# The routing branch's second product on four quadrants of the array, with image 0's transpositions moved

**Trace summary.** How to read it: one execution, slowest core, us unless ns; L and a number is a source line. 1 busy time by engine, 2 the same in 40 slices (tenths; PEclk the granted TensorE clock), 3 DMA queues, 4 the chain that set the end, 5 groups by cost and what they waited for, 6 DMA issues and landing times.

```text
span 266.5 us, 6842 instructions
## 1 busy us (share of the span) xinstructions
PE 245.8 (92%) x2185; PEld 189.2 (71%) x2185; DVE 195.1 (73%) x542; ACT 160.6 (60%) x376; POOL 110.1 (41%) x198
## 2 busy tenths in 40 slices
PE   0678799999999998999999999999999999999993
PEld 0678665454544455786888888998888888888873
DVE  3998999935919534798498997876768768678672
ACT  2024586456764746664658768667576675775741
POOL 2423332200000001345357467565675656747682
PEclk9999999999999999999999999999999999999998
DMA  7999100000000000000001001001010010000101
GB/s 215 356 320 364 52 2 2 1 4 0 2 2 0 0 2 0 1 25 22 20 20 41 20 22 42 20 22 39 22 39 20 20 39 20 28 31 20 39 23 58
DMA packets 9482, 13.18 MB, mean 49 GB/s; under 512 B 732, under 2 KB 8924, under 8 KB 9332
## 3 DMA queue, kind: packets, MB, share of 16 engines
q1 hardware_dynamic: 9428, 12.80, 14.8%
q10 hardware_dynamic: 32, 0.08, 0.2%
HBM read 8.69 MB, written 4.19 MB: 48 GB/s over the span
## 4 chain that ended last, share of the span: by engine, by line
PE 66%; DVE 13%; issue 9%; POOL 5%; ACT 3%; DMA 3%; SPq 0%; POOLq 0%; ACTq 0%; DVEq 0%
PE bank L1149 19%; PE bank L1287 9%; PE bank L1297 7%; PE bank L1243 7%; PE bank L1230 5%; PE bank L1304 4%; PE bank L1059 4%; DMA x_all<-in_x 3%; PE bank L1262 2%; PE bank L1159 2%; POOL prod L412 2%; PE bank L1203 2%; PE bank L1089 1%; DVE qt L983 1%; DVE stats L701 1%
## 5 line engine op out<-in xcount | busy, mean ns | idle before, releaser
L411 POOL TENSOR_TENSOR prod<-t_re,t_im 128x256 f32<-128x256 f32 x32 | 23.3, 730 | 58.0 <-DVE t_re L976 57.1
L957 DVE TENSOR_SCALAR xp<-sq_v,later_sb 128x512 f32<-128x512 f32 x32 | 17.6, 550 | 34.5 <-ACT sq_v L573 34.3
L1149 PE MATMUL bank<-z_all,split_h 128*64 128x450 f16 (+2 forms) x320 | 37.4, 374 | 1.3 <-ACT z_all L489 1.3
L1287 PE MATMUL bank<-later_sb,prod 128*128 128x128 f32 x256 | 36.5, 286 | 1.2 <-POOL prod L412 1.1
L421 POOL TENSOR_TENSOR waves<-folded 128x128 f32<-128x128 f32 x31 | 14.1, 456 | 51.3 <-DVE eo L964 51.2
L1287 PEld LDWEIGHTS bank<-later_sb,prod 128*128 128x128 f32 x256 | 31.1, 192 | 5.3 <-POOL prod L412 3.8
L1243 PE MATMUL bank<-later_sb,eo 128*128 128x128 f32 x256 | 34.0, 276 | 0.0
L1297 PE MATMUL bank<-qt,later_sb 128*128 128x256 f32 x128 | 32.9, 380 | 0.0
L603 ACT ACTIVATE folded<-bank,coef 128x128 f32<-128x128 f32 x32 | 11.8, 367 | 34.5 <-PE bank L1304 28.1
L1243 PEld LDWEIGHTS bank<-later_sb,eo 128*128 128x128 f32 x256 | 31.1, 192 | 1.0 <-issue 0.4
L1149 PEld LDWEIGHTS bank<-z_all,split_h 128*64 128x64 f16 x320 | 17.2, 110 | 18.3 <-issue 4.6
(11 more groups left out here) (159 smaller groups left out, 490.5 us busy)
## 6 DMA issues: line engine op xcount, KB each, us to landing
x_all<-in_x SPq DMA_DIRECT2D x8, 512.0 KB, 9.0
out<-x_all SPq DMA_DIRECT2D x32, 128.0 KB, 1.7
sp_t<-in_branch_s SPq DMA_DIRECT2D x1, 2560.0 KB, 15.5
later_sb<-in_later SPq DMA_DIRECT2D x1, 918.5 KB, 9.2
sym_all<-in_sym SPq DMA_DIRECT2D x1, 292.5 KB
early_sb<-in_early SPq DMA_DIRECT2D x1, 278.0 KB, 3.7
rwf_t<-in_branch_r SPq DMA_DIRECT2D x1, 256.0 KB, 12.2
kan_sb<-in_kan ACTq DMA_DIRECT2D x1, 80.8 KB, 3.2
```

The lines of the kernel that those rows point to most:

```text
L411: pool.tensor_tensor(prod[:, :, :, 0, :], halved[0][:, :, 0], halved[1][:, :, 1], ALU.subtract).then_inc(prod_ready, 1)
L1149: last = mm(dst[:, :, rows_out, cols_out], w[:, t, :], pixels(z_all[:, b:b + 2, part, :])[:, :, rows_in, cols_in], start=(n == 0 and t in ...
L1287: last = mm(bank[1][:, odd * C:(odd + 1) * C], prod[:, m, odd].rearrange("p a s -> p (a s)"), pw2_t[:, m, :], start=(m == 0), stop=(m == 1))
```

**Timings so far.**

- median of three runs: 268.7 us
- the profiled execution's own time: 268.3 us
- its span: 266.5 us
- mean granted TensorE clock: 0.997
- PE busy: 245.8 us (92%)
- DVE busy: 195.1 us (73%)
- ACT busy: 160.6 us (60%)
- POOL busy: 110.1 us (41%)

**Reference program.**

```python
r = relu(conv1x1(x, rw_fc1_w, rw_fc1_b))            # 128 -> 64 channels
r = relu(conv1x1(r, rw_conv_w, rw_conv_b))          # 64 -> 64: the routing branch's second product
r = conv1x1(r, rw_fc2_w, rw_fc2_b)                  # 64 -> 1024
routeing = softmax(r.mean((2, 3)).reshape(B, 4, 256), axis=1)
s = relu(conv3x3(x, sp_fc1_w, sp_fc1_b))            # 128 -> 64
s = conv3x3(s, sp_fc2_w, sp_fc2_b)                  # 64 -> 1024
spatial_routeing = softmax(s.mean((2, 3)).reshape(B, 4, 256), axis=1)
xp = star_scale * square(relu(einsum("bhwc,mc->bhwm", xc, w_pw1))) + star_bias
xf = rfft2(xp)
out = xp * spatial_weight(spatial_routeing) + irfft2(xf * weight(routeing))
out = einsum("bhwm,dm->bhwd", out, w_pw2)
```

**Modification.** The second product is now four products of a 64x64 block of weights with 256 columns. Row group `g` holds images 2g and 2g+1 of the tile; its two images go to column groups 0 and 1, both in bank 5+g. The weights stand in all four quadrants of `rwc_t`. The product waits until the tile before has been read out of the two banks. `second_hidden` reads one bank after the other, and `image_sums` unpacks the sums in the new order. As both banks now hold tile 7's product, `transform` is divided in two (`waves_of`, `turn_pixels`): image 0's transpositions come behind image 1's waves and wait for tile 7's reads, and expansion 2 stands between them and image 1's transpositions. On ScalarE `second_hidden(7)` now stands ahead of `spatial_mix(0)`.

```diff
--- before.py
+++ after.py
@@ -509,7 +509,7 @@
                 if it >= 1:
                     act.wait_ge(r2_ready, 2 * it)
                 for j in range(2):
-                    act.activation(r2[:, j, :], bank[5 + it % 2][:, j * HW:(j + 1) * HW], ACT.Relu,
+                    act.activation(r2[:, j, :], bank[5 + j][:, 0:HW], ACT.Relu,
                                    bias=bias_col[:, 2:3], accum_out=r2_sum[:, it, j:j + 1]).then_inc(r2_ready, 1)
 
             act.wait_ge(coef_ready[0], 1)
@@ -622,8 +622,8 @@
             spectrum(0)
             relu_square(1)
             conv_hidden(7)
+            second_hidden(7)
             spatial_mix(0)
-            second_hidden(7)
 
             def round_of(i, pair, j, between=None):
                 relu_square(i + 2)
@@ -912,7 +912,7 @@
                         rows_u = slice(HID * u, HID * u + HID)
                         dve.tensor_scalar(win_b[rows_u, 0:4, :, g, :], taps[rows_g, u:8:2], 1.0 / HW, None, ALU.mult).then_inc(sums_ready, 1)
                     dve.tensor_scalar(win_b[HID:P, 4, :, g, :], taps[rows_g, 8], 1.0 / HW, None, ALU.mult).then_inc(sums_ready, 1)
-                    dve.tensor_scalar(r2_b[:, :, g, :], r2_sum[rows_g, its, :], 1.0 / HW, None, ALU.mult).then_inc(sums_ready, 1)
+                    dve.tensor_scalar(r2_b[:, :, :, g], r2_sum[rows_g, its, :], 1.0 / HW, None, ALU.mult).then_inc(sums_ready, 1)
 
             by_filter = logit.rearrange("p (q f) b -> p q f b", f=NF)
             over = [P, 8, NF, NPAIR]
@@ -1156,7 +1156,14 @@
             def second_pointwise(it):
 
                 pe.wait_ge(r1_ready, it + 1)
-                mm(bank[5 + it % 2], rwc_t, r1[:, :], start=True, stop=True).then_inc(rwc_done, 1)
+                if it >= 1:
+                    pe.wait_ge(r2_ready, 2 * it)
+                for g in range(2):
+                    rows_g = slice(HID * g, HID * g + HID)
+                    for k in range(2):
+                        last = mm(bank[5 + g][HID * k:HID * k + HID, 0:HW], rwc_t[rows_g, HID * k:HID * k + HID], r1[rows_g, k * HW:(k + 1) * HW],
+                                  start=True, stop=True)
+                last.then_inc(rwc_done, 1)
 
             taps(0, 0)
             taps(0, 1)
@@ -1230,7 +1237,7 @@
                         last = mm(bank[0][:, t * MED:(t + 1) * MED], z[:, part, cols], w, start=(n == 0), stop=(n == 2))
                 last.then_inc(v_done, 1)
 
-            def transform(i, p):
+            def waves_of(i, p):
 
                 pe.wait_ge(eo_ready, 2 * i + 1)
                 if not isinstance(i, int) or i >= 1:
@@ -1243,12 +1250,22 @@
                         last = mm(dst[:, m, :, 64 * odd:64 * odd + 64], eo[:, odd, m * P:(m + 1) * P], forward[:, odd, :, :],
                                   start=True, stop=True)
                 last.then_inc(dft_done, 1)
-                if not isinstance(i, int) or i >= 1:
+
+            def turn_pixels(i, p):
+
+                if isinstance(i, int) and i == 0:
+                    pe.wait_ge(r2_ready, 2 * NIT)
+                else:
                     pe.wait_ge(qt_ready, i)
                 for m in range(2):
                     for t in range(2):
                         last = turn(bank[5][:, m * HW + t * P:m * HW + (t + 1) * P], xp[p][:, t, m * P:(m + 1) * P], P)
                 last.then_inc(xt_done, 1)
+
+            def transform(i, p):
+
+                waves_of(i, p)
+                turn_pixels(i, p)
 
             def mix(i, pair, j):
 
@@ -1320,7 +1337,7 @@
             taps(7, 2, 0, 5)
             pe.wait_ge(r1_ready, NIT - 1)
             pe.wait_ge(r2_ready, 2 * NIT - 2)
-            transform(0, 0)
+            waves_of(0, 0)
             expand(1)
             taps(7, 2, 5)
             second_pointwise(7)
@@ -1329,8 +1346,10 @@
 
             def round_of(i, pair, j, half=0, between=None):
                 if isinstance(i, int) and i == 0:
-                    transform(1, 1)
+                    waves_of(1, 1)
+                    turn_pixels(0, 0)
                     expand(2)
+                    turn_pixels(1, 1)
                 else:
                     if isinstance(i, int) and i == 4:
                         pe.wait_ge(copied, 2)
@@ -1386,7 +1405,7 @@
     con = {name: a.astype(np.float32) for name, a in constants().items()}
     twice = lambda a: np.concatenate([a, a])
     rwc = np.zeros((P, P), np.float32)
-    rwc[:HID, :HID] = rwc[HID:, HID:] = given["rw_conv_w"][:, :, 0, 0].T
+    rwc[:HID, :HID] = rwc[HID:, HID:] = rwc[:HID, HID:] = rwc[HID:, :HID] = given["rw_conv_w"][:, :, 0, 0].T
     early = packed(EARLY, P, {
         "ident": con["ident"], "group": con["group"], "apart": con["apart"], "grid1": given["grid1"],
         "spline1": given["spline_w1"].transpose(1, 2, 0), "base1": given["base_w1"].T, "scaler1": given["scaler1"].T,
```

**After the run.**

| | before | after |
|---|---|---|
| median of four runs | 268.68 us | 264.54 us |
| range | 268.43 to 271.92 | 264.46 to 264.84 |
| span of the profiled execution | 266.5 us | 263.0 us |
| PE busy | 245.8 us (92%) | 244.4 us (93%) |

What follows compares the result with a forecast made beforehand. It took TensorE to bound the kernel where the change acts: 268.7 - 3.4 (products) - 0.5 (order) = 264.8 us, put at 265.2 as some early gain may turn into waits for VectorE or ScalarE; range 263.6 to 268.2.

Steps and rivals of the forecast that it cites:

- the plain sum: Whole kernel: 268.7 less 3.4 for the products less 0.5 for the order gives 264.8 us.
- TensorE bounds the stage, and the gains reach the end: Where the change acts TensorE has work nearly all the time; busy in later rounds too, so both gains reach the end.
- The price of one product: Routing branch's second product: 1.05 us each falls to about 0.57, 0.48 less, if all four quadrants overlap.
- a weak sign in the profile before: Filter mix, four 256-column products in two row groups: successor starts 0.33 us behind, which looks like partial overlap of row groups.
- the strongest way to the other side: Row groups do not overlap, product takes 1.14 us, and image 0's later qt outweighs the filled wait: near 269.7 us.
- How many products count: Eight second products: tile 3's gain is lost in the wait for z_all; seven times 0.48 is 3.4 us.
- The new order, put at 0.5 us net: Round 0: expansion 2 fills part of TensorE's 1.03 us wait for qt, less image 0's later qt; net 0.5 us.
- The feared cost, a later `qt` of image 0: Round 0: qt of image 0 waits for transpositions now behind waves 1 and tile 7's reads; no separate size given.

**Why the prediction was right in its total, and wrong in two of its sizes.**

The kernel went from 268.68 to 264.54 us; predicted were 265.2 us, with 263.6 to 268.2 as the range, and 264.8 us as the plain sum. The main cause of the gain is that all four 64x64 quadrants of the array work at once: the routing branch's second product fell from 1.05 to 0.59 us. With quadrant products for seven of the eight tiles and the old order the kernel took 266.04 us, where the kernel before took 268.82 beside it: 2.8 us less. The second cause is the order of round 0: with the old product and the new order the kernel took 267.16 us, 1.7 us less.

**TensorE bounds the stage, and the gains reach the end: right.** The chain of waits runs through TensorE before and after. The lead that the changed kernel had at expansion 3, 3.4 us in the traces, was 3.5 us at the end of the span.

**The price of one product: right.** The prediction took 0.57 us, from a product over 64 rows in four column groups. Measured was 0.59 us. That row groups overlap as well as column groups had only a weak sign in the profile before. It was shown by separating them: with one tap between the two row groups' pairs, a pair took 0.58 us, PE's time in the product rose from 5.3 to 10.4 us, and the kernel took 269.6 us, no less than before the change. Without the overlap of row groups two pairs are 1.16 us, more than the whole product's 1.05; the prediction had named this as the strongest way to the other side, at 1.14 us a product. The Trainium skill, TensorE: Matmul & The Clock Gate, section The mechanism, describes packed tiles of different row groups as starting about 4 ns apart, with the whole taking the length of one matmul and those few ns. The overlap agrees with this case's trace: 0.59 us for four beside 0.58 for two. The length does not: one f32 product of 256 columns without a change of shape takes 0.43 us, and four quadrants would be at an estimated 0.44 us by that page; the measured 0.59 decides. Why it is 0.15 us longer no run shows; a change of shape stands on both sides of it.

**How many products count: six and not seven, and one of them smaller.** The prediction counted seven times 0.48 us, 3.4 us. It rightly left out tile 3, whose gain went into the wait for `z_all`, the input that ScalarE prepares (0.49 us before, 0.95 after, 0.46 more). It counted tile 7, whose gain is lost too: behind the shorter product TensorE waits 0.40 us for `eo`, which VectorE makes from image 1's expansion, and with the old long product in the new order the waves of image 1 came at the same distance behind those of image 0 (4.30 and 4.29 us). Such a loss it had only allowed for in general, in going from 264.8 to 265.2 us. And tile 0 gave 0.36 us. Five times 0.46 and 0.36 are 2.7 us.

**The new order, put at 0.5 us net: wrong, this is the step that failed.** It was mis-sized; measured was 1.7 us with the order alone, and in the traces the changed kernel gains 0.44 us from image 0's waves to image 1's and 7.01 - 5.83 = 1.18 us from there to expansion 3. Three things make it up. First, image 0's four transpositions no longer stand ahead of expansion 1: 0.44 us, on the path through ReLU, square and `eo` to waves 1. They take 0.46 us behind waves 1 instead, so this alone only moves work. Second, expansion 2 used to stand behind image 1's transpositions and their wait for `qt`, VectorE's product from image 0's transpositions; now it fills that wait, which fell from 1.03 to 0.20 us. This the prediction had seen, and counted too low. Third, a wait on which it put nothing is gone: TensorE idled 0.55 us in `compose` of image 0 until ScalarE had written `y_sb`, and ScalarE gets there only behind the ReLU of expansion 2 and four more instructions. With expansion 2 earlier, `y_sb` is there before TensorE needs it. The feared cost, a later `qt` of image 0, was small: `qt` started 1.73 us behind waves 1 instead of 1.45, and TensorE's wait for it is 0.20 us. With image 1's transpositions put back ahead of expansion 2 both waits came back, 0.85 us for `qt` and 0.56 us for `y_sb`, and the kernel took 265.91 us.

So the sum was near in part by luck, because the two errors went opposite ways: 0.7 us too much for the products and 1.2 us too little for the order.

**What to carry to other kernels.**

A block-diagonal matrix on the full array pays for its zeros. Here the blocks are 64x64, and four products on four quadrants, row groups in separate banks and issued one behind the other, ran in the time of two (0.59 and 0.58 us); one tap between the row groups took the whole gain back. The Trainium skill, PSUM — Partial Sum Buffer, section PSUM bank collisions raise a hardware error, says that different row tiles must not access one bank at the same time, so the second bank, and what its readers then hold up, belongs to the price; no run here shows what one bank would do.

When an instruction is moved, count both ends: what stood behind it comes earlier, an engine that waits for one thing can do the next independent one, and another engine's row of work that begins with the moved instruction comes earlier as a whole. For a saving at the end of a stage look first at what the following instruction waits for: here two of eight savings only lengthened a wait.

**What the runs showed of the hardware.**

Changes of shape cost time that no single duration shows. A lone tap between two pairs of quadrants cost 0.34 us instead of 0.21. The whole-array product of 512 columns held TensorE for 0.96 us where whole-array transpositions followed it (39.55 to 40.51 us), and for 1.06 us where taps on 64 columns did (47.63 to 48.69 us in the kernel before); four quadrants took 0.60 and 0.59 us in the same two places. So a saving of 0.46 us at one place was 0.36 at the other.

The start phase differs from execution to execution by more than parts of this change are worth. The filler products ahead of the tiles (L1089, 102 records) took 14.8 us of PE in the profiled execution before, 16.9 in that of the changed kernel and 20.0 in that with the order alone, and product 0 started at 39.55, 40.42 and 43.53 us. In the second a stretch from 16 to 20 us had a granted clock of 0.68, a mean of its two levels, 1.2 and 2.4 GHz. In the third the granted clock read 1.00 throughout the phase, though the same products took longer; why is open. That execution took 270.62 us, where its kernel's median is 267.16. So stages were compared by distances between stations, and not by their times from the span's start.
